# Stores of a projection stage divided between two queues

## The chip, the cores and the metric

The kernel runs on one core of a Trainium2 chip. The metric is the device time of one execution in microseconds; lower is better. The engines are TensorE (PE), VectorE (DVE), ScalarE (ACT), GpSimd (POOL) and SyncE (SP), which here only issues transfers. A DMA is issued by an engine into its own queue and carried out by the core's 16 DMA engines.

## The reference

A block of four batches of 2048 rows of 256 values goes through self-attention with 16 heads of 16 values, with a bias that depends on the clipped distance of two positions, then a layer norm, then eight experts that each pick 256 rows per batch, and another layer norm:

```python
qkv = q @ in_proj_weight.T + in_proj_bias
qh, kh, vh = jnp.split(qkv, 3, axis=-1)        # 16 heads of 16
qh = qh / math.sqrt(d)
scores = jnp.einsum('bhid,bhjd->bhij', qh, kh)
bias_r = jnp.einsum('bhid,rd->bhir', qh, rel_pe)
bias = jnp.take_along_axis(bias_r, rel, axis=-1)
out = jnp.einsum('bhij,bhjd->bhid', jax.nn.softmax(scores + bias, axis=-1), vh)
x = layernorm(x + out @ out_w.T + out_b)
x = layernorm(x + experts(x))                  # top 256 rows per expert
```

## The kernel before

The kernel is five stages, one after the other, each with its own program for every engine, and all engines end a stage before the next begins: `project`, `attention`, `merge`, `route`, `experts`. The change touches `project` and one load of `attention`.

`project` computes queries, keys and values. It loops over four batches b, over two groups g of eight heads (each group is 128 rows of queries or keys, heads by 16), and over four chunks c of 512 columns, so there are 32 units. In a unit TensorE makes queries (L755) and keys (L758) of 128 x 512 and values for 256 positions (L765). ScalarE adds the biases and writes each of three tensors (queries, and keys with two different additions) twice: to `whole` in full precision (L698, L700) and to part 0 of `parts[g]` in the type fp32r, which is the high part. VectorE adds the bias to the values and writes them into `v_sb[j]`, j = b % 2 (L735), and subtracts the high part from `whole` into part 1 of `parts[g]`, the low part (L739). Attention later uses high and low part together.

`parts` has two buffers, one per group, so a group can be computed while the other's are stored. Before ScalarE writes a group's first chunk and before VectorE begins a group, each waits on `parts_out[g]` until all stores of that buffer have landed. VectorE also waits on `v_out[j]` at a batch's start. ScalarE waits on `low_done` to reuse `whole`, and TensorE on `whole_done` and `v_kept` to reuse its banks in PSUM.

SP issues all stores in order, in its one queue. `store_half` (L643) follows each half of a group (two chunks), once VectorE has counted `low_done`: for each of two parts, queries, one form of the keys, and the other form, which for the first half takes three stores (64, 960 and 128 columns) and for the second half one. These are 8 stores for each part of a group, 16 in all. Each has eight heads as its outermost dimension in DRAM, then 16 rows, then up to 1024 columns. After each group `store_values` (L659) stores the values of eight of the 16 position tiles for all 16 heads, in runs of 8 x 17 floats. After a batch, `load_x` (L622) loads x for the batch after next in four transfers. GpSimd does two memsets (L683) and nothing else in the stage.

In `attention` SP loads the values of a head pair s (L169), 128 partitions by 272 floats.

Of the kernel before, what the change touches and what calls it, by code (L numbers as in the profile page):

```python
# [7 lines left out]
F32 = mybir.dt.float32  # L8
# [7 lines left out]
P = 128  # L16
B, L, E = 4, 2048, 256
H, D, K = 16, 16, 64
NH = B * H
NT = L // P  # L20
RB = 2 * P
PARTS = 2
KROWS = 3 * D
LA = L + P
CH = 512
NC = L // CH
TC = CH // P
SK_TILE = P * (3 * P + 1)
VW = D + 1
# [30 lines left out]
def attention(nc, q_parts, ka_parts, kb_parts, pe_parts, values, skew, heads_out, turns, x_rows):  # L60
# [4 lines left out]
    with ExitStack() as ctx:  # L65
        sb = lambda name, shape, dt: ctx.enter_context(nc.sbuf_tensor("a_" + name, shape, dt))
        ps = lambda name, shape, dt: ctx.enter_context(nc.psum_tensor("a_" + name, shape, dt))
        sem = lambda name: ctx.enter_context(nc.semaphore("a_" + name))
# [5 lines left out]
        v_in = [sb(f"v_in{j}", [P, NT, VW], F32) for j in range(2)]  # L74
# [25 lines left out]
        v_loaded = [sem(f"v_loaded{j}") for j in range(2)]  # L100
# [26 lines left out]
        def _(sp):  # L127
# [38 lines left out]
            def load_values(s):  # L166
                if s >= 2:
                    sp.wait_ge(v_spread, s - 1)
                sp.dma_start(v_in[s % 2][:, :, :], values[bass.ds(s, 1), :, :].rearrange(  # L169
                    "s p (n w) -> (s p) n w", w=VW)).then_inc(v_loaded[s % 2], 16)  # L170

            def store_acc(s):
                sp.wait_ge(acc_kept, s + 1)
# [396 lines left out]
def project(nc, x_t, w_t, b_cols, b_rows, pe_t, q_parts, ka_parts, kb_parts, pe_parts, values):  # L570


    with ExitStack() as ctx:
        sb = lambda name, shape, dt: ctx.enter_context(nc.sbuf_tensor("p_" + name, shape, dt))
        ps = lambda name, shape, dt: ctx.enter_context(nc.psum_tensor("p_" + name, shape, dt))
        sem = lambda name: ctx.enter_context(nc.semaphore("p_" + name))
        HALF = P // 2
        GH = P // D
        UB = 2 * NC
# [8 lines left out]
        parts = [sb(f"parts{j}", [P, PARTS, 3, L], F32R) for j in range(2)]  # L588
        v_sb = [sb(f"v_sb{j}", [P, H, NT, VW], F32) for j in range(2)]
# [14 lines left out]
        whole_done = sem("whole_done")  # L604
        low_done = sem("low_done")
        v_kept = sem("v_kept")
        v_const = sem("v_const")
        parts_out = [sem(f"parts_out{j}") for j in range(2)]
        v_out = [sem(f"v_out{j}") for j in range(2)]
        pe_out = sem("pe_out")  # L610
        STORES = PARTS * (5 + 3)

        block = ctx.enter_context(nc.Block())

        @block.sync
        def _(sp):
            sp.dma_start(w_sb[:, :, :], w_t.rearrange("(h p) n -> p h n", p=P)).then_inc(w_loaded, 16)

            def load_x(b, j):
                for c in range(NC):  # L620
                    cols = slice(HALF + c * CH if c else 0, HALF + (c + 1) * CH)
                    sp.dma_start(x_sb[j][:, :, cols], x_t[bass.ds(b, 1), :, cols].rearrange(  # L622
                        "b (h p) l -> p (b h) l", p=P)).then_inc(x_loaded[j][c], 16)

            load_x(0, 0)
            sp.dma_start(pe_sb[:, :], pe_t).then_inc(b_loaded, 16)
            sp.dma_start(bias_cols[:, :], b_cols).then_inc(b_loaded, 16)
            sp.dma_start(v_bias[:, :], b_rows[2:3, :].broadcast_to([P, E])).then_inc(b_loaded, 16)
            for h in range(GH):
                sp.dma_start(pe_ends[h * D:(h + 1) * D, :], pe_t[:, 0:2 * K + 1:2 * K],  # L630
                             allow_slow_non_contiguous=True).then_inc(b_loaded, 16)
            load_x(1, 1)
            sp.wait_ge(pe_step, 3)
            sp.dma_start(pe_parts.rearrange("a d r -> d a r"), pe_p[:, :, :].bitcast(F32)).then_inc(pe_out, 16)

            def store_half(b, g, half):

                sp.wait_ge(low_done, UB * b + NC * g + 2 * (half + 1))
                pair = bass.ds(H * b + GH * g, GH)
                lo, hi = half * L // 2, (half + 1) * L // 2  # L640

                def put(dst, a, lo, hi, tensor, at):
                    sp.dma_start(dst[pair, a, :, lo:hi], parts[g][:, a, tensor, at:at + hi - lo].bitcast(F32)).then_inc(parts_out[g], 16)  # L643

                for a in range(PARTS):
                    put(q_parts, a, lo, hi, 0, lo)
                    put(kb_parts, a, lo, hi, 2, lo)
                    if half:
                        put(ka_parts, a, lo, hi, 1, lo)
                    else:  # L650

                        put(ka_parts, a, 0, HALF, 2, 0)
                        put(ka_parts, a, HALF, hi, 1, HALF)
                        put(ka_parts, a, L, LA, 1, 0)

            def store_values(b, j, g):
                sp.wait_ge(v_kept, UB * b + NC * (g + 1))
                tiles = slice(g * NT // 2, (g + 1) * NT // 2)
                sp.dma_start(values[bass.ds(H * b, H), :, :].rearrange("h p (n w) -> p h n w", w=VW)[:, :, tiles, :].rearrange(  # L659
                    "p h n w -> p h (n w)"), v_sb[j][:, :, tiles, :].rearrange("p h n w -> p h (n w)")).then_inc(v_out[j], 16)  # L660

            def turn(i, more=True):
                for j in range(2):
                    b = 2 * i + j
                    for g in range(2):
                        for half in range(2):
                            store_half(b, g, half)
                        store_values(b, j, g)
                    if more:
                        load_x(b + 2, j)  # L670

            with sp.Fori(0, B // 2 - 1) as i:
                turn(i)
            turn(B // 2 - 1, more=False)
            for j in range(2):
                sp.wait_ge(parts_out[j], 16 * STORES * B)
                sp.wait_ge(v_out[j], 32 * (B // 2))
            sp.wait_ge(pe_out, 16)

        @block.gpsimd  # L680
        def _(pool):
            for j in range(2):
                pool.memset(v_sb[j][:, :, :, D:D + 1], 1.0).then_inc(v_const, 1)  # L683

        @block.scalar
        def _(act):
# [17 lines left out]
        @block.vector  # L704
        def _(dve):
            dve.wait_ge(b_loaded, 16 * (3 + GH))
            dve.tensor_scalar(unit_bias[:, :, 0], bias_cols[:, 0:2], 0.25, None, ALU.mult).then_inc(biases, 1)
            for side in range(2):
                for g in range(2):
                    dve.tensor_scalar(unit_bias[:, g, 1 + side:2 + side], bias_cols[:, 2 + g:3 + g], pe_ends[:, side:side + 1],  # L710
                                      None, ALU.add).then_inc(biases, 1)

            dve.tensor_scalar(pe_win[:, 0:2 * K], pe_sb[:, 0:2 * K], pe_sb[:, 0:1], None, ALU.subtract)
            dve.tensor_scalar(pe_win[:, 2 * K:RB], pe_sb[:, 2 * K:2 * K + 1].broadcast_to([D, RB - 2 * K]), pe_sb[:, 0:1], None,
                              ALU.subtract).then_inc(pe_step, 1)
            dve.wait_ge(pe_step, 1)
            dve.tensor_copy(pe_p[:, 0, :], pe_win[:, :]).then_inc(pe_step, 1)
            dve.wait_ge(pe_step, 2)
            dve.tensor_tensor(pe_p[:, 1, :], pe_win[:, :], pe_p[:, 0, :], ALU.subtract).then_inc(pe_step, 1)
            dve.wait_ge(v_const, 2)  # L720

            with dve.Fori(0, B // 2) as i:
                for j in range(2):
                    b = 2 * i + j
                    for g in range(2):
                        dve.wait_ge(parts_out[g], 16 * STORES * b)
                        if g == 0:
                            dve.wait_ge(v_out[j], 32 * i)
                        for c in range(NC):
                            u = UB * b + NC * g + c  # L730
                            cols = slice(c * CH, (c + 1) * CH)
                            dve.wait_ge(v_ready, u + 1)
                            n = 2 * (NC * g + c)
                            for t in range(2):
                                last = dve.tensor_tensor(v_sb[j][:, :, n + t, 0:D], ps_v[c % 2][:, t, :].rearrange("p (h d) -> p h d", d=D),  # L735
                                                         v_bias[:, :].rearrange("p (h d) -> p h d", d=D), ALU.add)
                            last.then_inc(v_kept, 1)
                            dve.wait_ge(whole_done, u + 1)
                            dve.tensor_tensor(parts[g][:, 1, :, cols], whole[c % 2][:, :, :], parts[g][:, 0, :, cols],  # L739
                                              ALU.subtract).then_inc(low_done, 1)  # L740
# [904 lines left out]
def post_norm_block(nc, x, x_t, w_t, b_cols, b_rows, pe_t, wo_t, ob_row, wr_t, turns, wqkv, wo, x_out):  # L1645

    dram = lambda name, shape, dt: nc.dram_tensor("between_" + name, shape, dt).ap()
    q_parts = dram("q_parts", (NH, PARTS, D, L), F32)
    ka_parts = dram("ka_parts", (NH, PARTS, D, LA), F32)
    kb_parts = dram("kb_parts", (NH, PARTS, D, L), F32)  # L1650
    pe_parts = dram("pe_parts", (PARTS, D, RB), F32)
    values = dram("values", (NH, P, NT * VW), F32)
    skew = dram("skew", (NT, SK_TILE), F32)
    heads = dram("heads", (NH, D + 1, L), F32)
    recips = dram("recips", (NH, L), F32)
# [39 lines left out]
```

## Time and profile before

| | |
|---|---|
| median of 3 runs | 4161.41 us (4157.56 to 4163.39) |
| the profiled execution | 4158.98 us |
| its span, first to last instruction | 4157.3 us |
| mean granted clock of TensorE | 0.927 |
| TensorE busy, share of span | 87% |
| VectorE, ScalarE, GpSimd busy | 72%, 66%, 20% |
| moved by DMA | 604.82 MB, 145 GB/s |

The span is one execution on the profiler's clock, and all places in time are microseconds from its start. The queue of SP appears as q1, that of ScalarE as q10, that of GpSimd as q0. The DMA share of a stretch is the mean busy share of 16 DMA engines; it can stand somewhat over 1, as packets overlap. A releaser is what ended an engine's wait.

### The profile page before, as it was taken

Reading aid. Unit: us, or ns where it says so; the run is one execution under the profiler, and the core shown is the slowest. Engines: PE = TensorE matmul, PEld = TensorE weight load, DVE = VectorE, ACT = ScalarE, POOL = GpSimd, SP = SyncE. Lnnn points to the kernel's source line nnn. Section 1 sums busy time; section 2 is a strip of 40 time slices with the busy share of each in tenths; the row PEclk is TensorE's granted clock in tenths of the full one; section 3 lists DMA queues with packets and bytes.
Section 4 is the critical chain, followed back from the end, with each engine's and each line's share of the span. In section 5 each row is a group of like instructions: output and inputs, shape, how many; then the busy total and the mean of one; then the engine's idle time right before and its main releaser. Section 6 shows DMA issues by size and latency. Waiting matters only on the chain. (4 is left out here: it accounts for less than half of the span.)

```text
span 4157.3 us, 68670 instructions
## 1 busy us (share of the span) xinstructions
PE 3624.0 (87%) x25147; PEld 1898.4 (46%) x25148; DVE 2978.4 (72%) x4423; ACT 2742.3 (66%) x5420; POOL 824.6 (20%) x760
## 2 busy tenths in 40 slices
PE   7640999999999999999999999999999997753883
PEld 4320544444444444444444444444444442642652
DVE  3213888888888888888888888888888882667354
ACT  4420388888888888888888888888888885110552
POOL 0000111112211112111121111211112110322674
PEclk9775799999999999999999999999999998865996
DMA  5665677566665565655566655566556640730565
GB/s 196 216 192 161 144 170 163 137 150 147 150 146 136 142 157 145 147 138 143 143 154 148 141 142 145 149 152 142 139 147 149 149 107 27 266 135 3 125 150 130
DMA packets 427004, 604.82 MB, mean 145 GB/s; under 512 B 33120, under 2 KB 373696, under 8 KB 406208
## 3 DMA queue, kind: packets, MB, share of 16 engines
q1 hardware_dynamic: 392352, 559.76, 52.4%
q0 software_dynamic: 13312, 20.98, 2.7%
q10 hardware_dynamic: 21024, 19.93, 1.4%
q8 instruction: 191, 3.13, 0.3%
q14 instruction: 125, 1.02, 0.1%
HBM read 358.49 MB, written 245.21 MB: 145 GB/s over the span
## 5 line engine op out<-in xcount | busy, mean ns | idle before, releaser
L292 ACT ACTIVATE a_probs<-a_ps_ring 128x512 f32<-128x512 f32 x4096 | 2206.8, 604 | 553.8 <-PE a_ps_ring L425 549.5
L355 DVE TENSOR_REDUCE a_maxima<-a_ps_a 128x1 f32<-128x1024 f32 x1024 | 1254.3, 1225 | 349.4 <-PE a_ps_a L395 316.6
L361 DVE CUSTOM_DVE_ANT_1 a_s_win<-a_ps_b,a_bias_win 128x1024 f32<-128x1024 f32 x960 | 1175.9, 1225 | 174.3 <-PE a_ps_b L395 172.3
L475 PE MATMUL a_ps_acc<-a_probs,a_v_head 128*32 128x512 f32 x8192 | 1091.0, 605 | 0.0
L257 POOL TENSOR_TENSOR a_s_win<-a_s_win,a_neg_max 128x1024 f32<-128x1024 f32 (+2 forms) x320 | 487.7, 1545 | 2462.3 <-DVE a_neg_max L370 2462.3
L425 PE MATMUL a_ps_ring<-a_q_st,a_ka 64*128 64x512 f32 (+3 forms) x2304 | 867.9, 420 | 0.5 <-ACT a_probs L292 0.4
L425 PE MATMUL a_ps_ring<-a_q_st,a_kb 64*128 64x512 f32 (+3 forms) x2048 | 726.3, 405 | 0.2 <-ACT a_probs L292 0.2
L395 PE MATMUL a_ps_a<-a_ka,a_q_st 64*128 64x512 f32 (+3 forms) x1664 | 603.4, 430 | 20.6 <-DVE a_maxima L355 20.0
L425 PEld LDWEIGHTS a_ps_ring<-a_q_st,a_kb 64*128 64x128 f32 x2048 | 335.7, 184 | 621.9 <-ACT a_probs L292 441.9
L425 PEld LDWEIGHTS a_ps_ring<-a_q_st,a_ka 64*128 64x128 f32 x2304 | 413.2, 183 | 445.3 <-ACT a_probs L292 193.5
L395 PE MATMUL a_ps_b<-a_kb,a_q_st 64*128 64x256 f32 (+3 forms) x1664 | 575.9, 359 | 0.9 <-DVE a_maxima L361 0.8
L439 PE MATMUL a_ps_ring<-a_ident,a_s_win 128*128 128x128 f32 x2048 | 501.8, 307 | 19.4 <-ACT a_probs L292 0.4
L299 ACT ACTIVATE a_bias_rows<-a_ps_ring 128x512 f32<-128x512 f32 x512 | 302.5, 592 | 170.8 <-PE a_ps_ring L448 140.2
L439 PEld LDWEIGHTS a_ps_ring<-a_ident,a_s_win 128*128 128x128 f32 x2048 | 223.9, 140 | 285.9 <-issue 144.1
L390 PE MATMUL a_ps_b<-a_ka,a_q_st 64*128 64x256 f32 x1024 | 316.2, 309 | 0.0
L395 PEld LDWEIGHTS a_ps_b<-a_kb,a_q_st 64*128 64x128 f32 x1664 | 311.1, 187 | 8.5 <-DVE a_maxima L361 6.8
L448 PE MATMUL a_ps_ring<-a_pe_st,a_q_st 48*128 48x256 f32 x1024 | 219.9, 296 | 94.4 <-DMA a_q_st<-between_q_parts 94.4
L395 PEld LDWEIGHTS a_ps_a<-a_ka,a_q_st 64*128 64x128 f32 x1664 | 257.0, 186 | 24.7 <-DVE a_maxima L355 24.5
L395 PE MATMUL a_ps_a<-a_kb,a_q_st 64*128 64x512 f32 (+3 forms) x768 | 236.9, 362 | 16.9 <-DMA a_q_st<-between_q_parts 16.9
L395 PE MATMUL a_ps_b<-a_ka,a_q_st 64*128 64x512 f32 (+3 forms) x640 | 247.0, 394 | 2.4 <-DVE a_maxima L361 2.4
L475 PEld LDWEIGHTS a_ps_acc<-a_probs,a_v_head 128*32 128x32 f32 x8192 | 161.1, 108 | 137.6 <-ACT a_probs L292 3.4
L448 PEld LDWEIGHTS a_ps_ring<-a_pe_st,a_q_st 48*128 48x128 f32 x1024 | 172.6, 191 | 105.9 <-issue 94.8
(209 smaller groups left out, 2927.8 us busy)
## 6 DMA issues: line engine op xcount, KB each, us to landing
between_skew<-a_bias_rows SPq DMA_DIRECT2D x256, 512.0 KB, 8.0
a_bias_win<-between_skew SPq DMA_DIRECT2D x128, 512.0 KB, 4.5
a_bias_win<-between_skew SPq DMA_DIRECT2D x128, 384.0 KB, 6.8
a_ka<-between_ka_parts SPq DMA_DIRECT2D x128, 272.0 KB, 9.2
a_q_st<-between_q_parts SPq DMA_DIRECT2D x128, 256.0 KB
a_kb<-between_kb_parts SPq DMA_DIRECT2D x128, 256.0 KB, 10.8
a_ka<-between_ka_parts SPq DMA_DIRECT2D x128, 136.0 KB, 10.2
between_q_parts<-p_parts SPq DMA_DIRECT2D x32, 512.0 KB
```

The lines of the kernel that those rows point to most:

```text
L257: pool.tensor_tensor(tiles, tiles, shift, ALU.add).then_inc(win_shifted, 1)
L292: act.activation(probs[:, 4 * (n % 2) + c, :], ps_ring[unit % 3][:, :], ACT.Exp).then_inc(ring_used, 1)
L299: act.activation(bias_rows[:, t:t + 2, :], ps_ring[unit % 3][:, :].rearrange("p (t r) -> p t r", t=2), ACT.Copy).then_inc(ring_used, 1)
L355: dve.tensor_reduce(maxima[buf][:, t, 0:1], ps_a[:, :], AX.X, ALU.max).then_inc(max_a, 1)
L361: dve.tensor_tensor_reduce(out=kept, in0=ps_b[:, :].rearrange("p (a w) -> p a w", a=2), in1=bias_win[:, 0:t + 2:t + 1, :], scale=1.0, scal ...
L390: last = pe.matmul(out[:, CH:CH + RB], lhs, ka[j][rows1, t * P:t * P + RB], start=True, stop=True)
L395: last = pe.matmul(out[:, col:col + many * P], lhs, src[rows1, n * P:(n + many) * P], start=True, stop=True)
L425: last = pe.matmul(out[:, at * P:to * P], src[rows2, n * P:(n + 1) * P], q_st[r % QS][rows2, (q0 + at) * P:(q0 + to) * P], start=True, sto ...
L439: last = pe.transpose(out[:, at:at + P], s_win[:, 2 + NT * (r % 2) + q, w * P:(w + 1) * P], ident[:, :])
L448: last = pe.matmul(out[:, h * RB:(h + 1) * RB], q_st[j][64:64 + KROWS, (t + h) * P:(t + h + 1) * P], pe_st[64:64 + KROWS, :], start=True, ...
L475: last = pe.matmul(ps_acc[32 * c:32 * c + 32, :], v_head[r % 3][:, n, :], probs[:, 4 * (n % 2) + c, :], start=n == 0, stop=n == NT - 1)
```

## The change

The stores of the low parts (part 1) are issued by GpSimd in its own queue, still after `low_done`, and counted on a new pair of semaphores, `low_out`. SP stores the high parts (part 0) only, and waits for `whole_done`, ScalarE's count, in place of `low_done`. ScalarE's wait for `parts_out[g]` now covers high parts alone; VectorE waits for `low_out[g]`. The scratch tensor `values` in DRAM is laid out by batch, position in a tile, head, so that a batch's values are stored once, after its second group, in one run per partition; before, they went in two stores of 16 runs per partition each. The load of values in attention follows the new layout. The order and sizes of the stores of parts are unchanged otherwise.

```diff
@@ load_values (attention)
-                sp.dma_start(v_in[s % 2][:, :, :], values[bass.ds(s, 1), :, :].rearrange(
-                    "s p (n w) -> (s p) n w", w=VW)).then_inc(v_loaded[s % 2], 16)
+                sp.dma_start(v_in[s % 2][:, :, :], values[s // H, :, s % H, :].rearrange(
+                    "p (n w) -> p n w", w=VW)).then_inc(v_loaded[s % 2], 16)
@@ project
+        low_out = [sem(f"low_out{j}") for j in range(2)]
-        STORES = PARTS * (5 + 3)
+        STORES = 5 + 3
+
+        def put_half(eng, b, g, half, a, out):
+            pair = bass.ds(H * b + GH * g, GH)
+            lo, hi = half * L // 2, (half + 1) * L // 2
+
+            def put(dst, lo, hi, tensor, at):
+                eng.dma_start(dst[pair, a, :, lo:hi], parts[g][:, a, tensor, at:at + hi - lo].bitcast(F32)).then_inc(out, 16)
+
+            put(q_parts, lo, hi, 0, lo)
+            put(kb_parts, lo, hi, 2, lo)
+            if half:
+                put(ka_parts, lo, hi, 1, lo)
+            else:
+                put(ka_parts, 0, HALF, 2, 0)
+                put(ka_parts, HALF, hi, 1, HALF)
+                put(ka_parts, L, LA, 1, 0)
@@ SP
             def store_half(b, g, half):
-                sp.wait_ge(low_done, UB * b + NC * g + 2 * (half + 1))
...
-                for a in range(PARTS):
-                    put(q_parts, a, lo, hi, 0, lo)
...
+                sp.wait_ge(whole_done, UB * b + NC * g + 2 * (half + 1))
+                put_half(sp, b, g, half, 0, parts_out[g])
-            def store_values(b, j, g):
-                sp.wait_ge(v_kept, UB * b + NC * (g + 1))
...
+            def store_values(b, j):
+                sp.wait_ge(v_kept, UB * (b + 1))
+                sp.dma_start(values[bass.ds(b, 1), :, :, :].rearrange("b p h w -> (b p) (h w)"),
+                             v_sb[j][:, :, :, :].rearrange("p h n w -> p (h n w)")).then_inc(v_out[j], 16)
@@ turn
                         for half in range(2):
                             store_half(b, g, half)
-                        store_values(b, j, g)
+                    store_values(b, j)
@@ GpSimd
+            for b in range(B):
+                for g in range(2):
+                    for half in range(2):
+                        pool.wait_ge(low_done, UB * b + NC * g + 2 * (half + 1))
+                        put_half(pool, b, g, half, 1, low_out[g])
+            for g in range(2):
+                pool.wait_ge(low_out[g], 16 * STORES * B)
@@ VectorE
-                        dve.wait_ge(parts_out[g], 16 * STORES * b)
+                        dve.wait_ge(low_out[g], 16 * STORES * b)
                         if g == 0:
-                            dve.wait_ge(v_out[j], 32 * i)
+                            dve.wait_ge(v_out[j], 16 * i)
@@ scratch
-    values = dram("values", (NH, P, NT * VW), F32)
+    values = dram("values", (B, P, H, NT * VW), F32)
```

## Rows read from the trace of the kernel before

**Rows 1.** The page, part 2: TensorE and DMA, tenths, 40 slices.

```profile
PE   7640999999999999999999999999999997753883
...
DMA  5665677566665565655566655566556640730565
```

**Rows 2.** Timeline of 330 to 352 us: start, duration, instruction, idle before.

```profile
331.87 1.49 SPq L659 DMA_DIRECT2D between_values<-p_v_sb  x1
351.07 3.52 POOL L244 MEMSET a_s_win<- 128x4096 f32 x1 [349.24 <-POOLq L573]
```

**Rows 3.** Windows by stage: length, busy time, clock, DMA share, GB/s.

```profile
0.00:351.00 351.00, 184.80 (x512) 103.03 (x512) 81.59 (x105) 118.93 (x196) 1.20 (x6) 0.77 0.60 199
...
400.00:3500.00 3100.00, 3055.94 (x21437) 1497.28 (x21434) 2504.42 (x3136) 2454.34 (x4788) 537.93 (x448) 0.99 0.59 142
```

**Rows 4.** Waits, 0 to 351 us: total, times, longest; SP's own last.

```profile
DVE p_v_sb L735 <- DMA between_ka_parts<-p_parts: 113.0, 6, 23.6
ACT p_whole L698 <- DMA between_ka_parts<-p_parts: 106.2, 6, 21.7
...
PE p_ps_q L755 <- ACT p_parts L700: 92.1, 9, 18.0
DVE p_parts L739 <- ACT p_parts L700: 47.7, 32, 3.3
...
SPq L643 <- DVE p_parts L739: 14.5, 3, 8.9
```

**Rows 5.** Timeline of TensorE, first matmuls of two units in a row.

```profile
35.30 1.88 PE L755 MATMUL p_ps_q<-p_x_sb,p_w_sb 128*128 128x512 f32 x4
...
40.46 1.88 PE L755 MATMUL p_ps_q<-p_x_sb,p_w_sb 128*128 128x512 f32 x4
```

**Rows 6.** Timeline of SP's queue over one group's stores.

```profile
128.35 2.26 SPq L659 DMA_DIRECT2D between_values<-p_v_sb  x1
130.66 16.02 SPq L643 DMA_DIRECT2D between_q_parts<-p_parts  x1
146.72 0.64 SPq L643 DMA_DIRECT2D between_kb_parts<-p_parts  x1
...
160.44 1.39 SPq L643 DMA_DIRECT2D between_q_parts<-p_parts  x1
...
169.38 1.46 SPq L659 DMA_DIRECT2D between_values<-p_v_sb  x1
```

**Rows 7.** Windows: x; parts; parts; values with parts; zeros; output.

```profile
190.00:192.00 2.00, 2.00 (x3) 0.67 (x2) 1.05 (x3) 2.00 (x4) 0.00 (x0) 0.50 1.02 340
...
222.00:224.00 2.00, 0.00 (x0) 0.00 (x0) 0.00 (x0) 0.00 (x0) 0.00 (x0) 0.50 0.52 203
288.00:290.00 2.00, 0.00 (x0) 0.00 (x0) 0.00 (x0) 0.00 (x0) 0.00 (x0) 0.61 0.52 208
260.00:262.00 2.00, 0.00 (x0) 0.00 (x0) 0.00 (x0) 0.00 (x0) 0.00 (x0) 0.50 0.91 228
358.00:360.00 2.00, 0.00 (x0) 0.00 (x0) 1.52 (x2) 0.00 (x0) 1.76 (x2) 0.50 1.09 387
4139.00:4141.00 2.00, 0.00 (x0) 0.00 (x0) 1.20 (x4) 0.00 (x0) 0.00 (x0) 0.50 0.97 410
```

**Rows 8.** DMA of 24 to 351 us: SP's queue, its share of 16 engines.

```profile
q1 hardware_dynamic: 36096, 64.62, 59.9%
```

**Rows 9.** GpSimd's transfers in experts: durations min, median, max; to landing.

```profile
L1420 POOL DMA_INDIRECT e_xg<-between_x_rows,e_idx x64: 949/993/1189, 3845.9 to 4068.0; - x64
...
DMA to landing us min/median/max: 2.9/3.1/7.6
...
L1430 POOL DMA_INDIRECT between_x_sum<-e_y,e_idx_add x64: 1551/1594/1715, 3889.1 to 4131.2; - x64
```

**Rows 10.** Timeline: VectorE's subtraction of the second chunk, and SP's first store.

```profile
22.56 1.76 DVE L739 TENSOR_TENSOR p_parts<-p_whole,p_parts 128x1536 fp32r<-128x1536 f32 x1 [1.04 <-ACT p_parts L700]
...
24.35 0.76 SPq L643 DMA_DIRECT2D between_q_parts<-p_parts  x1
```

**Rows 11.** Timeline of GpSimd: two gathers in a row.

```profile
3845.95 1.19 POOL L1420 DMA_INDIRECT e_xg<-between_x_rows,e_idx  x1 [0.19 <-issue]
3847.44 0.96 POOL L1420 DMA_INDIRECT e_xg<-between_x_rows,e_idx  x1 [0.30 <-issue]
```

More of the change, by code:

```diff
@@ L636, in store_half @@
             def store_half(b, g, half):
-                sp.wait_ge(low_done, UB * b + NC * g + 2 * (half + 1))
[L639 to L643, printed above, removed]
-                for a in range(PARTS):
-                    put(q_parts, a, lo, hi, 0, lo)
[L647 to L654, printed above, removed]
-            def store_values(b, j, g):
-                sp.wait_ge(v_kept, UB * b + NC * (g + 1))
-                tiles = slice(g * NT // 2, (g + 1) * NT // 2)
-                sp.dma_start(values[bass.ds(H * b, H), :, :].rearrange("h p (n w) -> p h n w", w=VW)[:, :, tiles, :].rearrange(
-                    "p h n w -> p h (n w)"), v_sb[j][:, :, tiles, :].rearrange("p h n w -> p h (n w)")).then_inc(v_out[j], 16)
+                sp.wait_ge(whole_done, UB * b + NC * g + 2 * (half + 1))
[4 more added lines that the diff above has]
+                             v_sb[j][:, :, :, :].rearrange("p h n w -> p (h n w)")).then_inc(v_out[j], 16)
             def turn(i, more=True):
@@ L676, in _ @@
                 sp.wait_ge(parts_out[j], 16 * STORES * B)
-                sp.wait_ge(v_out[j], 32 * (B // 2))
+                sp.wait_ge(v_out[j], 16 * (B // 2))
             sp.wait_ge(pe_out, 16)
```

## The prediction

> **What bounds the kernel now.** I read the page first. TensorE is busy for 87% of the span, but in the first slices of the 40 its digits are 7, 6 and 4 while DMA shows 5 to 6 [rows 1]. The changed code runs only there, so I cut the span into stages. `project` lasts until 351.07 us, where GpSimd's first memset of `attention` stands, and its last store is issued at 331.87 [rows 2]. Up to 351 us TensorE works 184.8 us of 351, ScalarE 118.9, VectorE 81.6; from 400 to 3500 us TensorE is busy for 3055.9 of 3100 [rows 3]. So attention is bound by its computation, and `project` by something else. The waits name it: VectorE waits 113.0 us and ScalarE 106.2 us for stores of `parts` to land, in six pauses each, and TensorE then waits 92.1 us for ScalarE [rows 4]. Nothing else reaches 50 us. The engines could do a unit (one of 32: group, chunk of 512 columns) in 40.46 - 35.30 = 5.16 us [rows 5], eight groups (batch, half of the heads) in 8 x 4 x 5.16 = 165 us.
>
> So the stores set the pace, about 41 us a group: two values stores in a row are issued at 128.35 and 169.38 [rows 6], and 327 us for eight groups say the same. Is it their issue or their transfer? SP issues sixteen stores of `parts` in about a microsecond or two each and stands 16.02 us on one [rows 6], with no semaphore left to wait for in the list (14.5 us in the whole stage, three times) [rows 4]. That is a full queue: transfer, not issue. The windows show the width of it. Where only `parts` stores run, the DMA share is 0.52, at 203 and 208 GB/s [rows 7]: half of the 16 DMA engines work, and the other half stand still. Where x loads run alone, it is 1.02 at 340 GB/s; where values stores run beside them, 0.91 but only 228 GB/s. Stores that use all 16 reach 387 GB/s (the zeros for skew) and 410 GB/s (the output) [rows 7]. The bound is thus eight DMA engines. All `parts` stores have eight heads as their outermost DRAM dimension.
>
> The account of those eight from 24 to 351 us: `parts` has (8 x 512 + 2 x 512 + 2 x (480 + 64 + 32)) KB = 6272 KB a group, 6.42 MB, at 206 GB/s 31.2 us, times eight 249 us. x for batches 2 and 3: 4 x 1056 KB (three chunks of 512 and one of 576 KB are 2112 KB a batch), 4.3 MB at 340 GB/s, 13 us. The queue's engine time is 0.599 x 16 x 327 = 3134 us [rows 8]. Less 249 x 8.3 = 2070 and 13 x 16.3 = 212, it leaves 852 for eight values stores, 106 each, 6.6 us on 16 engines: 53 us. Sum 315 against 327 elapsed, a ratio of 1.038. The eight engines are almost never idle.
>
> **The change, part by part.** Low parts move from SP to GpSimd: 64 of the 128 stores, 3136 KB a group, in the same shapes. On SP this halves the stores to 15.6 us of eight engines a group. On GpSimd's queue nothing stands in this stage but two memsets, so its waits on `low_done` hold up nobody there. The issue price isn't in this stage; the nearest rows are its gathers and scatters of 128 rows, 0.99 and 1.59 us with 0.30 between [rows 9, 11]. Eight stores a group are 10.3 to 15.1 us, under any pace forecast below: hidden. If each took over 5.1 us, it would show (below).
>
> What decides is on which DMA engines GpSimd's stores run, and no row shows it. Bounds: on the same eight, the low parts cost what they cost now; on the other eight, they cost these nothing. I take half. A division by whole stores would be uneven: a group's low parts are five stores of 512 KB and one each of 480, 64 and 32; four and four, taken in turn, are 2016 and 1120 KB, 80 or 45 us of the eight's time for all groups where even halves are 62, so the total of the sum below moves by 18 us either way. The rows it is nearest to are those of stores by all 16, 387 and 410 GB/s [rows 7]: the eight idle engines can take stores at the rate of the others.
>
> Values: eight stores of 1088 KB in runs of 544 bytes (eight tiles of 17 floats) become four, in which each partition has one run of 17,408 bytes on both sides. Before: 6.6 us of 16 engines each, 53 in all. After: 8.9 MB at 387 to 410 GB/s, 22 to 23 us. A saving of 30 us, and no long row argues for less. The loads of values in attention keep their run of 1088 bytes and only step further in DRAM; they hide under TensorE, as before.
>
> High parts go at `whole_done`, not `low_done`: the first store at about 22.5 instead of 24.35 us, since VectorE's subtraction of the second chunk begins at 22.56 [rows 10]. A gain of 1.8 us once. The waits move: ScalarE writes `parts` part 0 when SP's stores of it have landed; VectorE waits for GpSimd's, and behind it stand its adds of values and the subtractions, for which ScalarE, then TensorE wait. With two queues on the same eight engines this costs nothing as long as these have work; they do, because the other group's four units are computed (20.6 us) while one group's stores run (27 us). TensorE's part of 165 us plus the 7 of its first wait is hidden below a total over 200.
>
> Sum for the eight engines: high 8 x 15.6 = 125; low, half of them, 62; values 22; x 13: 222, times 1.038 = 230.4 us. From 22.5 this ends `project` at 252.9 instead of 351.1: minus 98.2 us. Everything behind it, 3806 us of the span, stays. The profiled execution took 4158.98 us around its span of 4157.3; less 98.2 that is 4060.8, and its distance to the median shown, 4161.41, is 2.4. I forecast **4063 us** for the median.
>
> A rule bears on the unseen point. The Trainium skill, "DMA: Bandwidth & Descriptors", section "Why a DMA increments its semaphore by 16 and not by 1", says a transfer uses the largest number up to 16 that divides both outermost dimensions, that queues fed in hardware take the lowest-numbered engines, and that GpSimd's takes consecutive ones from a rotating cursor (with some direct copies on all 16). The 0.52 share agrees with the first half; no row shows the cursor. By it GpSimd's eight-headed stores would fall on the two halves of the engines in turn, which is the uneven form of my case, and not a third outcome.
>
> **The rivals.**
> *No extra width.* GpSimd's stores use the same eight engines, or DRAM takes no more of these strided rows than the 206 GB/s seen. For it: every stretch with `parts` stores alone stays at 0.52, and no row shows two queues storing them at once. Against: 387 and 410 GB/s for other stores. Then 125 + 125 + 22 + 13 = 285, times 1.038 = 296, end at 318: minus 33, 4128 us. The same page, section "Issuing engines are not separate DMA queues", says that more issuing engines only save time on the issuing sequencer; by that rule this case is the one that comes.
> *GpSimd's queue binds (slower).* If a store goes out only after the one before has landed, its price is issue 1.6 plus landing. A gather of 128 rows takes 3.1 us to land [rows 9] and a store of 512 KB at 206 GB/s 2.6 us of transfer against well under 1 for a gather, so about 1.6 + 5.0 = 6.6 for six large stores and 1.6 + 3.1 for two small ones, 49 a group, 392 in all, from 24.4 to 416: plus 65, 4226 us. It decides from 327 / 64 = 5.1 us a store. Against: gathers are issued 1.5 us apart [rows 11] with 3.1 to land, so more than one is under way.
> *GpSimd is slow, not serial.* 3.5 to 5 us a store: 224 to 320 us for 64, a gain of 6 to 100, middle 4108 us. For it: gathers and scatters are its only rows; direct stores may cost more.
> *The change does only its values part* would be the first rival; none where it doesn't do what it says is left beside it.
>
> **How the numbers follow.** Half shared, with the uneven forms: 0.62. No extra width: 0.24. Slow GpSimd: 0.06. Serial GpSimd: 0.05. The low parts entirely on idle engines, bound by computation (165 + 7, and a last group's high stores, 16) near 190 us, 161 saved (4000 us): 0.03. The likeliest case alone, by the 18 us either way, saves 80 to 117: 4044 to 4081. For 8 in 10 I reach from 4036 (8 us beyond the lighter form) to 4132, which takes in most of the first rival. A measurement of this kernel can tell about 0.2%, 8.3 us. All of the first three cases and the last are faster by more but for an edge of the slow one, to which I add that unseen costs eat the gain: faster 0.90, same 0.04, slower 0.06.
>
> **What would show it.** Right: the first memset of attention near 253 us; GpSimd's 64 stores at 1 to 2 us each; DMA shares of 0.75 and above in store-only windows; ScalarE's pauses for `parts` a few us instead of 20; values stores landing without the stretch at 0.91 and 228 GB/s; attention's length unchanged. Wrong: the share still 0.52 with both queues going (first rival), or pauses of GpSimd's sequencer on its own stores with VectorE waiting for `low_out` (the others). What would overturn it most is the engine assignment, which I took without a row.

## The result, and the profile after

| | before | after |
|---|---|---|
| median of 3 runs | 4161.41 us | 4113.29 us (4104.87 to 4117.72) |
| ratio | | 0.9883, 95% interval 0.9855 to 0.9910 |
| span of the profiled execution | 4157.3 us | 4103.0 us |
| mean granted clock of TensorE | 0.927 | 0.933 |
| end of `project` | 351.07 us | 298.35 us |

The kernel is 48.1 us faster, 1.2%. The forecast was 98, so it had the sign and the place, and twice the size. The median lies in the range, and outside the likeliest case's own.

The timeline shows the last store of the stage and the first instruction behind it, for [rows 2]:

```profile
281.30 2.08 SPq L660 DMA_DIRECT2D between_values<-p_v_sb  x1
298.35 3.51 POOL L244 MEMSET a_s_win<- 128x4096 f32 x1 [34.76 <-POOLq L573]
```

The stage is 52.7 us shorter, of 54.3 in the span; the rest is unchanged. The windows (columns as in [rows 3]) show a stretch of the stage, the whole of it from the first stores, and attention at the same distance from its start as before:

```profile
60.00:100.00 40.00, 23.77 (x75) 13.79 (x73) 9.98 (x12) 15.80 (x28) 4.69 (x8) 0.85 0.93 254
...
24.00:298.00 274.00, 160.94 (x467) 91.05 (x465) 75.43 (x91) 109.67 (x182) 37.84 (x64) 0.80 0.81 236
...
347.00:3447.00 3100.00, 3055.75 (x21444) 1496.59 (x21442) 2503.77 (x3136) 2456.13 (x4791) 537.90 (x448) 0.99 0.59 142
```

TensorE's 3055.75 us in attention answer to 3055.94. The DMA share in the stage rose from 0.60 to 0.81, so the idle engines do work now. But look at what a busy engine moves. In [rows 7] with `parts` stores alone it was 203 GB/s over 0.52 x 16 = 8.3 engines, 24.4 GB/s each. Here it is 254 over 0.93 x 16 = 14.9: 17.1 GB/s. The width came, and a third of the speed went.

The waits of the stage, for [rows 4], SP's own last two:

```profile
POOL between_q_parts L620 <- DVE p_parts L747: 205.5, 15, 33.0
DVE p_parts L747 <- ACT p_parts L708: 105.8, 32, 25.1
ACT p_whole L706 <- DMA between_ka_parts<-p_parts: 66.4, 4, 22.6
...
PE p_ps_q L763 <- ACT p_parts L708: 62.0, 8, 20.7
...
SPq L620 <- ACT p_parts L708: 25.2, 6, 7.3
SPq L678 <- DMA between_values<-p_v_sb: 14.4, 1, 14.4
```

ScalarE still stands before SP's high parts, 66.4 us in four pauses where it was 106.2 in six. VectorE now waits behind ScalarE; its wait for low parts to land is one of 2.4 us. GpSimd waits for work 205.5 us: the low parts are not what is late. The full queue is still SP's: a q store stands at it 12.11 us, after x loads that took 19.75 to issue:

```profile
69.04 19.75 SPq L640 DMA_DIRECT2D p_x_sb<-in_x_t  x4
88.83 12.11 SPq L620 DMA_DIRECT2D between_q_parts<-p_parts  x1
```

GpSimd takes 0.59 us to issue a store:

```profile
44.56 0.59 POOL L620 DMA_DIRECT2D between_kb_parts<-p_parts  x1
```

The DMA queues from 24 to 298 us, packets, MB and share of 16 engines, for [rows 8]:

```profile
q1 hardware_dynamic: 11450, 38.91, 45.9%
q0 software_dynamic: 12672, 25.73, 35.1%
```

The two come to 0.81 x 16 x 274 = 3551 engine-us, where the same 64.6 MB took 3134 before. The trace's packet records say which grew. Packets of 4096 bytes took 0.178 us in the mean before (0.16 from 31 to 50 us, with `parts` stores alone); after, 0.203 in SP's queue and 0.242 in GpSimd's. More than half of them still took 0.159 in either queue; a slow tail raises the means, with one in ten over 0.33 us in SP's and over 0.48 in GpSimd's. The values' packets of 17,408 bytes took 1.08 us in the mean, the fastest of them 0.65.

### The profile page after: what moved, and what is told of

Same layout as the page of the kernel before. It is cut to its first block and busy times, and to the rows that moved or that the text cites. A ratio compares the mean times of both kernels' runs of the same rounds, so it can differ in the third digit from the quotient of the medians.

```text
span 4103.0 us, 68669 instructions
## 1 busy us (share of the span) xinstructions
PE 3613.0 (88%) x25148; PEld 1894.4 (46%) x25148; DVE 2978.0 (73%) x4423; ACT 2742.6 (67%) x5420; POOL 862.0 (21%) x824
```

## The experiments

The theory to test had two parts. A: the number of DMA engines that a store occupies, and which ones, sets the stage's length. B: something makes packets slow once all 16 work, and the values store may be part of it. Ratios below are against runs of the kernel before on the same chip.

**The two halves of the change alone.** `only_queue` keeps the values stores of before; `only_values` keeps one queue.

```diff
# only_queue: against the changed kernel
-                    store_values(b, j)
+                        store_values(b, j, g)
# only_values: against the kernel before
-                        store_values(b, j, g)
+                    store_values(b, j)
```

> Only the queues part of the change: low parts by GpSimd, high parts at whole_done; values in two stores per batch in short runs as before. Theory A (my sum): the queues give 98 - 31 = 67 us of the stage and the values 31, so this is some 15 to 25 us faster than before as the whole change gave only 48 to 53: the shortfall lies here. Theory B (values): the values store gave nothing or hurts, its long runs block the engines; then this kernel is as fast as the full change or faster, 48 us or more below before.

> Only the values part: all stores of parts stay on SP in one queue after low_done; a batch's values are stored once, one run of 17,408 bytes per partition. My sum says 30 us faster than before (53 us of 16 engines fall to 22). The rival says 0 to 10, because the long runs are read slowly beside the stores of parts.

`only_queue`: 4135.25 us, 0.9943 (0.9927 to 0.9960), 21.8 us less than 4157.01. `only_values`: 4138.47 us, 0.9953 (0.9937 to 0.9970), 18.5 less. The sum, 40, is near the change's 48. `only_queue` lies in the 15 to 25 of theory A, `only_values` between its two forecasts, 30 and up to 10. So both halves fell short of my sum: the values gave 18.5 of 31 and the queues about 22 to 30 of 67. Theory B in its simple form, that the values' long runs hurt, is refuted. The values alone still took 24.7 us from issue to landing, and their packets 1.01 us, in one queue: they are slow beside `parts` stores with one queue as with two.

**On which engines GpSimd's stores run.** Both kernels issue GpSimd's stores in pairs of a small and a large one; only the order in a pair differs. Small ones are 16 columns cut off a block, or the small pieces of the keys.

```diff
+            for sliver, big in zip(slivers, blocks):
+                for store in (sliver, big):       # large_first: (big, sliver)
+                    put(*store)
```

> As the changed kernel, but GpSimd issues its stores in pairs, a small one (64 to 512 bytes a row) and then a large one, twelve a group instead of eight. Theory A (GpSimd's stores with eight outermost rows go to the two halves of the DMA engines in turn): all the large ones fall on one half. If that is the half that SP doesn't use, the first eight carry only 125 + 22 + 13 us, the stage falls from 298 to 200 to 230 us, DMA share 0.9 and above, 4020 to 4050 us. Theory B (spread over all 16 at all times): nothing changes but 32 more small stores, 4110 +-10. Theory C (the same eight): 4110 too, share near 0.5.

> The same pairs with the large store first. Theory A: the large ones fall on the other half, the one opposite to the kernel with the small store first; if that was the free one, these are SP's eight: the stage 310 to 330 us, share near 0.55, 4120 to 4145 us, 70 us or more above its twin. Theories B and C: within 5 us of its twin.

`small_first`: 4078.18 us, 0.9811 (0.9795 to 0.9828). `large_first`: 4189.94 us, 1.0080 (1.0063 to 1.0097). The same bytes by the same queues, 112 us apart, by order alone. The stage ends at 269.00 and 378.57. Windows of `small_first`, then of `large_first`:

```profile
60.00:100.00 40.00, 38.06 (x113) 21.68 (x112) 19.00 (x22) 26.46 (x45) 12.30 (x21) 0.96 1.01 311
```

```profile
60.00:100.00 40.00, 25.82 (x74) 14.56 (x73) 9.97 (x12) 14.19 (x24) 7.05 (x12) 0.83 0.57 182
```

The share is 1.01 in the one and 0.57 in the other: the large stores fall on the free half or on SP's half. So GpSimd's stores of eight rows take the halves in turn, and the first of its queue goes to SP's. (The trace does not name the engine of a packet; this is read from the order and the shares.) This is the rotating cursor of the Trainium skill, "DMA: Bandwidth & Descriptors", section "Why a DMA increments its semaphore by 16 and not by 1"; the 112 us agree with it. In the changed kernel the odd stores of a group (512, 32, 64 and 512 KB, 36% of its bytes) therefore share SP's engines. Both kernels are slower than the ranges I gave, and in both a busy engine moves less than 24.4 GB/s: 311 / 16.2 = 19.2 and 182 / 9.1 = 20.0.

**A second hardware queue.** ScalarE issues the low parts, between its units.

```diff
+                        if c == 3:
+                            put_half(act, b, g, 0, 1, low_out[g])
+                        if g and c == 1:
+                            put_half(act, b, 0, 1, 1, low_out[0])
...
+                act.wait_ge(low_done, UB * (b + 1))
+                put_half(act, b, 1, 1, 1, low_out[1])
```

> As the changed kernel, but the low parts are issued by ScalarE on its own hardware queue instead of by GpSimd; ScalarE issues them between its units once low_done allows. Theory A (width comes from where GpSimd's stores run, not from having a second queue): both hardware queues use the same eight engines for these stores, the DMA share stays near 0.6, the stage ends at 325 to 340 us, no better than the kernel with only the values part, 4130 to 4150 us. Rival (a second queue by itself fills the engines): near the changed kernel, 4110 us, share 0.8.

4176.96 us, 1.0040 (1.0026 to 1.0055). The share from 24 to 180 us is 0.55 at 183 GB/s: a second queue by itself adds no engine, so the rival falls. The time is worse than my 4130 to 4150. ScalarE itself stands at its full queue now:

```profile
ACT p_whole L703 <- issue: 133.2, 12, 21.3
```

But the eight engines had work throughout: packets of `parts` come to 2428 engine-us, over eight engines 303 us, and with 28 for the values and 12 for x that is 343 of the stage's 354 from its first store. `only_values` has 2152 engine-us and 269 us for the same `parts`. In the mean 4096 bytes took 0.190 us in SP's queue and 0.198 in ScalarE's, against 0.170 with one queue. The stage is 44 us longer than that of `only_values`, and 34 of them lie here. This stretch has `parts` stores alone, in the two queues, at 175 / 8.2 = 21.3 GB/s a busy engine:

```profile
52.00:66.00 14.00, 6.98 (x24) 3.98 (x22) 4.94 (x6) 6.18 (x11) 0.00 (x0) 0.96 0.51 175
```

**Stores on all 16 engines.** The scratch tensors are laid out part first, so that heads and rows merge into one dimension of 128.

```diff
-    q_parts = dram("q_parts", (NH, PARTS, D, L), F32)
+    q_parts = dram("q_parts", (PARTS, NH, D, L), F32)
...
-                    sp.dma_start(dst[pair, a, :, lo:hi], parts[g][...].bitcast(F32))
+                    sp.dma_start(dst[a, pair, :, lo:hi].rearrange("h d l -> (h d) l"), parts[g][...].bitcast(F32))
...
-                    for at, n in ((0, 2), (2, 1)):
+                    for at, part in ((0, 0), (1, 1), (2, 0)):
```

`wide_values` has this on `only_values` (one queue), `wide_two` on the changed kernel (two queues), `wide_two_pad` adds row pitches of 8704 bytes.

> One queue, SP's, with values stored once, but the scratch tensors of parts are laid out part first, so that a store's eight heads by 16 rows are one DRAM dimension of 128 (attention loads the keys in three pieces of 16 rows instead of one of 32 and one of 16). Theory A (the width of the store decides): share 0.9 and above, and the stage falls from 332 us to 210 to 250, 4020 to 4060 us. The size of it tells the second thing that is open: at 26 GB/s an engine as with eight engines it would be bound by computation, near 200 us; if 16 engines share some 280 GB/s, 60 MB take 225 to 240 us. Rival (two queues are needed): 4138 us as with the values part alone.

> The same layout with the two queues of the changed kernel: all stores of both queues on all 16 engines. If the slower packets come from two queues on one engine, it is slower than the one-queue form by 10 us or more, with a mean of 4096-byte packets above 0.2 us; if they come from the load on memory alone, it is within 5 us of it.

> As the two-queue wide form, but the rows of queries and of one form of keys stand 8704 bytes apart in DRAM instead of 8192 (the other form already does). If rows at a power of two slow the packets, this is 10 us or more faster than its twin; else within 3 us.

`wide_values`: 4010.99 us, 0.9643 (0.9627 to 0.9659). `wide_two`: 4015.72, 0.9656 (0.9639 to 0.9672). `wide_two_pad`: 4012.90, 0.9647 (0.9631 to 0.9663). One queue that uses every engine beats the changed kernel by some 100 us, and a second queue adds nothing. Timeline and window of `wide_values`:

```profile
201.31 3.52 POOL L244 MEMSET a_s_win<- 128x4096 f32 x1 [199.49 <-POOLq L573]
```

```profile
60.00:100.00 40.00, 38.05 (x118) 22.10 (x118) 19.36 (x22) 26.46 (x45) 0.00 (x0) 1.00 1.03 394
```

TensorE is busy for 38.05 of 40 us at a granted clock of 1.00: the stage is bound by computation now, and ends some 18 us after the last unit. A busy engine moves 394 / 16.5 = 23.9 GB/s, packets of 4096 bytes take 0.163 us and the values' 0.72, landing 9.7 us after issue (median) where it was 24.7. So sixteen busy engines do not slow each other by themselves, and 394 GB/s refutes a limit of memory near 280. `wide_two` has 0.165 and 0.169 us: two queues do not slow the packets of 128-row stores, as they did those of eight-row stores in `act_queue`; it lies 4.7 us above the one-queue form, less than the 10 that this would have given. The pitch of the rows makes 2.8 us, within overlapping intervals: nothing.

**Is it the addresses?** `narrow_first` has the layout and the key loads of `wide_two`, but a spare row behind each head keeps heads and rows from merging.

```diff
# narrow_first, against wide_two
-    q_parts = dram("q_parts", (PARTS, NH, D, L), F32)
+    q_parts = dram("q_parts", (PARTS, NH, D + 1, L), F32)
...
-                    eng.dma_start(dst[a, pair, :, lo:hi].rearrange("h d l -> (h d) l"), ...
+                    eng.dma_start(dst[a, pair, 0:D, lo:hi], ...
```

> The control of the wide forms: the changed kernel with its two queues and the same part-first layout and the same three key loads as the wide forms, but with a spare row behind each head's 16, so that heads and rows can't merge and every store of parts keeps eight outermost rows. Theory A (the split of a store over engines decides both the number of engines and, by mixing two splits of the same partitions, the packets' time): as the changed kernel, 4113 +-10 us, 4096-byte packets at 0.20 to 0.24 us in the mean. Rival (the order of addresses in DRAM decides): near the wide forms, under 4050 us, packets at 0.17.

4126.03 us, 0.9908 (0.9890 to 0.9926), 3 us above the range given. Packets of 4096 bytes take 0.205 and 0.244 us, as in the changed kernel (0.203, 0.242), and the window has its share and its slowness:

```profile
60.00:100.00 40.00, 26.32 (x82) 14.99 (x80) 10.72 (x14) 14.22 (x24) 4.70 (x8) 0.89 0.92 263
```

A spare row is all that lies between 4016 and 4126 us. The part-first order of addresses is not the cause of the gain, the width of a store is.

**The values and the start, once stores are wide.**

```diff
# wide_early, against wide_values
-                sp.wait_ge(low_done, UB * b + NC * g + 2 * (half + 1))
                 for a in range(PARTS):
+                    sp.wait_ge((whole_done, low_done)[a], UB * b + NC * g + 2 * (half + 1))
```

`wide_old_values` is the kernel before with the wide layout and nothing else.

> The wide form on one queue with the kernel before's values stores, two a batch in runs of 544 bytes. The values stores cost 38 us of 16 engines at their undisturbed 0.037 us a packet, against 22 for long runs; so 15 to 20 us above the wide form with values stored once if transfers set the pace, and less, 5 to 10, if computation (172 us) already does: 4015 to 4030 us.

> The wide form on one queue, values once, and the high parts stored as soon as whole_done allows, the low ones at low_done. The first store and the last group start 1.8 us earlier: 0 to 4 us faster than the wide form without it, 4007 to 4011 us. If it is slower, SP's wait between the halves of the stores opened gaps.

`wide_old_values`: 4009.31 us, 0.9638 (0.9622 to 0.9654). That is the layout alone, with one queue and the short values runs, and it is as fast as `wide_values`; my 15 to 20, and 5 to 10, were too high, as transfers are no longer the bound. Runs of 544 bytes took 0.032 us here and 0.042 in the kernel before. `wide_early`: 4007.08 us, 0.9632 (0.9616 to 0.9648), as expected, and the lowest of all; but its intervals and those of the other wide forms overlap, so no gain is shown.

## Why the prediction was wrong

**Right:** the bound. `project` waited for eight of 16 DMA engines, and attention and the rest were not touched. The account of those eight pointed at the lever: stores on all 16 took 150 us off. The start at 22.55 us, the work that never runs out for the first eight engines and the absence of queueing behind GpSimd held; GpSimd's issue was 0.59 us, under the 0.99 to 1.59 of the rows. The split between the halves came out as the lighter of the two forms, for which the prediction had 4044 us. Two of its signs did not come: ScalarE's pauses for `parts` were still up to 22.6 us long, and the values stores took 28.0 us in the median from issue to landing.

**Where it failed:** in the sentence "the eight idle engines can take stores at the rate of the others", with the 387 and 410 GB/s as nearest rows. The rates of the sum were those of one kind of store at a time. The nearest row was another of [rows 7], 0.91 at 228 GB/s: there stores of eight rows and stores of 128 ran together, at 228 / 14.6 = 15.7 GB/s a busy engine. I read it as the price of short values runs, which the change would take away. But `only_values` has the long runs, and where both kinds run together a busy engine moves 266 / 16.2 = 16.4 GB/s:

```profile
80.00:88.00 8.00, 4.48 (x15) 2.47 (x13) 0.00 (x0) 0.00 (x0) 0.00 (x0) 0.93 1.01 266
```

So it was the price of eight-row stores in company, and the change made company the stage's usual state.

The sum again with the measured terms, for the first eight engines. High parts: 1277 engine-us in the packet records, over eight engines 160 us (forecast 125). Low parts: 36% of the 0.351 x 16 x 274 = 1539 engine-us, over eight, 69 (an estimate, as it takes GpSimd's packets as equally slow on both halves; forecast 62, and 45 for the lighter form, so the packets made 24 of it). Values: 551 over 16, 34 (forecast 22). x: 179 over 16, 11 (forecast 13). Together 274 us, against 274 elapsed and 222 forecast. The high parts carry 35 of the 52 us, the values 12, the low parts 7, x takes 2 back. The prediction's factor of 1.038 had 8 us in reserve, which leaves about the 45 us between the 98.2 forecast for the stage and the 52.7 measured. The mis-sized step is thus the rate at which the stores move, above all in the term of the high parts: 15.6 us a group, which took 20.

**The values' term** was also too dear before: 53 us came out as a remainder of 852 engine-us. The packet records give the values stores 687 of them, 43 us of 16 engines; 158 more belong to `parts` stores, whose packets took 2228 engine-us and not the 2070 of the sum. The change to long runs was worth 18.5 us by itself, not 31.

**The rivals.** No extra width is refuted by the 0.81 share and by `small_first`, though its 4128 us missed by no more than 15. The Trainium skill, "DMA: Bandwidth & Descriptors", section "Issuing engines are not separate DMA queues", says that more issuing engines only save time on the issuing sequencer. Here that does not hold for GpSimd's queue, which reached idle engines; ScalarE's queue agrees with it, at a share of 0.55. GpSimd's queue never bound: GpSimd waits for work for 205.5 us.

**Open:** why packets of eight-row stores are slow. For stores of 128 rows it is shown that neither sixteen busy engines, nor two queues, nor the row pitch slows them. For stores of eight rows it takes less. `act_queue` has them slow in two queues, with no store of another kind beside them. And in the kernel before, the first stores of the stage are slower still, though no other transfer runs beside them. Here are two microseconds of them, and four microseconds a little later (columns as in [rows 3]):

```profile
26.00:28.00 2.00, 2.00 (x7) 0.80 (x6) 0.93 (x1) 1.04 (x2) 0.00 (x0) 1.00 0.49 78
32.00:36.00 4.00, 4.00 (x15) 2.52 (x14) 2.25 (x3) 2.42 (x5) 0.00 (x0) 1.00 0.54 207
```

Eight engines are busy in both stretches, at 78 GB/s in the first, where 4096 bytes take 0.41 us in the mean. In `wide_values` they take 0.17 in the same two microseconds. So these stores are slow when they start, settle to 0.16 after some five microseconds when nothing else runs, and stay partly slow in company. In kernels that mix the two kinds, two engines might read the same partitions of SBUF at once. That is a guess that no run varied, and it would not explain these two cases, in which all stores have eight rows and run on the same eight engines, by the shares of 0.51 and 0.49. Nor is the distance of two heads in DRAM the reason: it is 256 KB in the changed kernel and 136 KB in `narrow_first`, and their packets are alike, in these first microseconds too (0.39 us both, from 24 to 26 us). No run here shows the cause.

## What to carry to other kernels

When the DMA share sits at a round fraction in a stretch that waits for transfers, look at the outermost dimension of the transfers before adding a queue: a layout that merges it to 128 was worth 150 us here, the second queue some 22 to 30 us. A rate taken from transfers that run alone, and long after their start, is not their rate in company: take the row in which all run. And a remainder of an account holds what the terms do to each other; it isn't what one of them would give back.

## What the runs showed of the hardware

GpSimd's stores with eight outermost rows go to the two halves of the DMA engines in turn; the order of small and large ones in its queue was worth 112 us. 128-row stores reached 394 GB/s over 40 us, with TensorE, ScalarE and VectorE at work. Stores with eight outermost rows moved 78 GB/s just after they began and 207 GB/s some microseconds later, on the same number of busy engines.
